# A Mamba-style and feed-forward sandwich on 8 cores: x cast to bf16 by its own load and normalized in place

## The edit

x is loaded by GpSimd's queue, which casts f32 to bf16 on the way, two tiles to a transfer, straight into ln1; before, SyncE's queue loaded it as f32 into 36 buffers. The bf16 copies for the statistics (xc, on three engines) are gone: TensorE reads ln1. In quarter 0 the squares are split between ScalarE and VectorE. The norm works in place in ln1 on four tiles to an instruction, with r1 and mr1 read with a stride of zero across the tiles; GpSimd does none of it any more. Quarters 2 and 3 have their statistics one slot later (in slots 2 and 3), their norm is cut in two parts around the chain of slots 2 and 3, and slot 5 waits for quarters 2 and 3 one after the other. The loads of the constants move to SyncE's queue, and x, the weight slabs and dtw (in two parts) are issued in another order.

```diff
-            g.dma_start(chanv[:, :], chanv_h).then_inc(q_cn, 16)
...
+            def x_load(g8):
+                Q, j = g8 // 8, g8 % 8
+                g.dma_start(x_tiles(Q, 2 * j, 2), bass.AP(x_h.tensor, 2 * j * 128 * L + Q * HW,
+                                                          [[L, 128], [128 * L, 2], [1, HW]])).then_inc(q_x[g8], 16)
...
+            for g8 in range(8):
+                x_load(g8)
+            slab_load(0)
             g.wait_ge(v_cn, 1)
...
-            g.wait_ge(q_x[8], 16)
-            slab_load(0)
-            g.wait_ge(v_m1, 4)
-            g.dma_start(dtwst[:, :], dtw_h).then_inc(q_dtw, 16)
+            for g8 in range(8, 16):
+                x_load(g8)
+            g.dma_start(dtwst[:, 0:640], dtw_h[:, 0:640]).then_inc(q_dtw, 16)
             slab_load(1)
-            g.wait_ge(t_q1, 32)
             slab_load(2)
-            for i in range(32, 36):
-                cast_x(i)
-            g.wait_ge(t_in, 1)
+            for g8 in range(16, 24):
+                x_load(g8)
             slab_load(3)
-            for i in range(36, 56):
-                cast_x(i)
-
-            g.wait_ge(v_u1, 48)
+            for g8 in range(24, 32):
+                x_load(g8)
             slab_load(4)
-            for i in range(56, 64):
-                cast_x(i)
-            for j in range(8):
-                i = 49 + 2 * j
-                g.wait_ge(v_m1, 16)
-                if j >= 2:
-                    g.wait_ge(p_ln1, j - 1)
-                g.tensor_mul(bk(u1p, j % 2), xs[XSLOT[i]][:, :], r1[:, :]).then_inc(p_u1, 1)
-                g.wait_ge(p_u1, j + 1)
-                g.tensor_sub(bk(ln1[1], 2 * (2 * j + 1) + 1), bk(u1p, j % 2), mr1[:, :]).then_inc(p_ln1, 1)
+            g.dma_start(dtwst[:, 640:NC * 128], dtw_h[:, 640:NC * 128]).then_inc(q_dt2, 16)
...
         def sy(y):
-            for i in range(64):
-                Q, d = i // 16, i % 16
-                if XPREV[i] >= 0:
-                    y.wait_ge(v_u1, XPREV[i] + 1)
-                y.dma_start(xs[XSLOT[i]][:, :], x_h[d * 128:(d + 1) * 128, Q * HW:(Q + 1) * HW]).then_inc(q_x[XSLOT[i]], 16)
+            y.dma_start(chanv[:, :], chanv_h).then_inc(q_cn, 16)
...
# TensorE: statistics, two tiles to a step
+            def stats(g8):
...
+                t.wait_ge(q_x[g8], 16)
+                for e in range(2):
+                    t.matmul(bank(2), ones_bf[:, :], bk(ln1[Q // 2], 2 * (2 * j + e) + Q % 2),
+                             start=(j == 0 and e == 0), stop=(j == 7 and e == 1))
...
                 for k in range(ND):
-                    if s == 0 and k < ND - 2:
-                        stat1(18 + k)
-                    t.wait_ge(v_ln1, 16 * s + k + 1)
+                    t.wait_ge(v_ln1, 4 * s + k // 4 + 1)
...
                     first_slot(0)
+                    for g8 in range(8, 16):
+                        stats(g8)
                     first_slot(1)
-                elif n < 3:
-                    i0 = 16 * (n + 1)
+                elif n < 4:
+                    g0 = 8 * n
...
                     if n == 5:
-                        t.wait_ge(v_ln1, 56)
-                        t.wait_ge(p_ln1, 8)
-                    proj(pj, slab, 0, h, (0, 1)).then_inc(t_in, 1)
+                        t.wait_ge(v_ln1, 12)
+                        proj(pj, slab, 0, h, (0,))
+                        t.wait_ge(v_ln1, 16)
+                        proj(pj, slab, 0, h, (1,)).then_inc(t_in, 1)
...
# VectorE
-                for e, d in enumerate(range(0, ND, 2 if Q == 3 else 1)):
...
-                    v.tensor_mul(bk(u1, e % 2), xs[XSLOT[i]][:, :], r1[:, :]).then_inc(v_u1, 1)
-                    v.wait_ge(v_u1, j + 1)
-                    v.tensor_sub(bk(ln1[Q // 2], 2 * d + Q % 2), bk(u1, e % 2), mr1[:, :]).then_inc(v_ln1, 1)
+                for c in range(c0, c1):
+                    four = x_tiles(Q, 4 * c, 4)
+                    v.tensor_mul(four, four, over_tiles(r1, 4)).then_inc(v_u1, 1)
+                    v.wait_ge(v_u1, 4 * Q + c + 1)
+                    v.tensor_sub(four, four, over_tiles(mr1, 4)).then_inc(v_ln1, 1)
...
-            norm1(0)
-            norm1(1)
+            for Q in range(2):
+                stat_math(Q)
+                norm_tiles(Q, 0, 4)
             for n in range(NS):
                 taps(n)
+                if n in (3, 4):
+                    norm_tiles(n - 1, 0, 2)
                 if n >= 1:
                     chain(n - 1)
-                if n in (1, 2):
-                    norm1(n + 1)
+                if n in (3, 4):
+                    norm_tiles(n - 1, 2, 4)
+                if n in (2, 3):
+                    stat_math(n)
```

More of the change, by code:

```diff
@@ L55, in conv_before @@
     return sum(4 if SLOTS[m][1] == 0 else 6 for m in range(n))
[L59 to L62, removed]
 UNITS = []
@@ L174, in build_nc @@
         q_cn, q_dtw = sem("q_cn"), sem("q_dtw")
-        q_x = [sem(f"q_x{j}") for j in range(36)]
+        q_x = [sem(f"q_x{j}") for j in range(32)]
+        q_dt2 = sem("q_dt2")
         q_in = [sem(f"q_in{j}") for j in range(5)]
@@ L193, in build_nc @@
         v_ut, t_ft, s_ft = sem("v_ut"), sem("t_ft"), sem("s_ft")
-        v_xc, v_cn, v_m1, v_u1, v_ln1 = sem("v_xc"), sem("v_cn"), sem("v_m1"), sem("v_u1"), sem("v_ln1")
+        v_sq1, v_cn, v_m1, v_u1, v_ln1 = sem("v_sq1"), sem("v_cn"), sem("v_m1"), sem("v_u1"), sem("v_ln1")
         v_cv, v_drv, v_scan, v_car = sem("v_cv"), sem("v_drv"), sem("v_scan"), sem("v_car")
@@ L201, in build_nc @@
         v_ra2, v_fa = sem("v_ra2"), sem("v_fa")
-        s_xc, s_cn, s_sq1, s_m1, s_tap = sem("s_xc"), sem("s_cn"), sem("s_sq1"), sem("s_m1"), sem("s_tap")
+        s_cn, s_sq1, s_m1, s_tap = sem("s_cn"), sem("s_sq1"), sem("s_m1"), sem("s_tap")
         s_e, s_dt, s_dk, s_X, s_gth = sem("s_e"), sem("s_dt"), sem("s_dk"), sem("s_X"), sem("s_gth")
@@ L208, in build_nc @@
         p_id, v_w43 = sem("p_id"), sem("v_w43")
-        p_xc, p_u1, p_ln1, p_tr = sem("p_xc"), sem("p_u1"), sem("p_ln1"), sem("p_tr")
+        p_tr = sem("p_tr")
         t_q1, t_in, t_dt, t_gate = sem("t_q1"), sem("t_in"), sem("t_dt"), sem("t_gate")
@@ L260, in build_nc @@
         xs5 = at("xs5", 2 * 5 * HW, BF16, 173)
-        xc = at("xc", 4 * HW, BF16, 183)
-        xsq = at("xsq", 4 * HW, BF16, 187)
+        xsq = at("xsq", 8 * HW, BF16, 3)
         m1 = at("m1", HW, F32, 191)
@@ L267, in build_nc @@
         mr1 = at("mr1", HW, BF16, 196)
[L268 to L273, removed]
         rr = at("rr", TH, BF16, 161)
@@ L314, in bk, with x_tiles, over_tiles @@
             return t[:, i * HW:(i + n) * HW]
+        def x_tiles(Q, d, n):
+            v = ln1[Q // 2][:, :].rearrange("p (d s c) -> p d s c", s=2, c=HW)
+            return v[:, d:d + n, Q % 2, :]
+        def over_tiles(t, n):
+            return bass.AP(t, 0, [[HW, 128], [0, n], [1, HW]])
         def bks(t, i, step, base=0, total=None):
@@ L362, in gp, with slab_load @@
         def gp(g):
-            g.dma_start(chanv[:, :], chanv_h).then_inc(q_cn, 16)
-            g.dma_start(gsc[:, :], gsc_h).then_inc(q_cn, 16)
-            g.dma_start(usc[:, :], usc_h).then_inc(q_cn, 16)
-            g.dma_start(dsc[:, :], dsc_h).then_inc(q_cn, 16)
+            def x_load(g8):
+                Q, j = g8 // 8, g8 % 8
+                g.dma_start(x_tiles(Q, 2 * j, 2), bass.AP(x_h.tensor, 2 * j * 128 * L + Q * HW,
+                                                          [[L, 128], [128 * L, 2], [1, HW]])).then_inc(q_x[g8], 16)
+            def slab_load(cc):
+                g.dma_start(slabs[cc % 5][:, 0:D], win_h[cc]).then_inc(q_in[cc % 5], 16)
+                g.dma_start(slabs[cc % 5][:, D:2 * D], wgt_h[cc]).then_inc(q_gt[cc % 5], 16)
+            for g8 in range(8):
+                x_load(g8)
+            slab_load(0)
             g.wait_ge(v_cn, 1)
@@ L369, in gp @@
                             channel_multiplier=-1).then_inc(p_id, 1)
-            def slab_load(cc):
-                g.dma_start(slabs[cc % 5][:, 0:D], win_h[cc]).then_inc(q_in[cc % 5], 16)
-                g.dma_start(slabs[cc % 5][:, D:2 * D], wgt_h[cc]).then_inc(q_gt[cc % 5], 16)
[L375 to L378, removed]
-            g.wait_ge(q_x[8], 16)
-            slab_load(0)
-            g.wait_ge(v_m1, 4)
-            g.dma_start(dtwst[:, :], dtw_h).then_inc(q_dtw, 16)
+            for g8 in range(8, 16):
+                x_load(g8)
+            g.dma_start(dtwst[:, 0:640], dtw_h[:, 0:640]).then_inc(q_dtw, 16)
             slab_load(1)
-            g.wait_ge(t_q1, 32)
             slab_load(2)
-            for i in range(32, 36):
-                cast_x(i)
-            g.wait_ge(t_in, 1)
+            for g8 in range(16, 24):
+                x_load(g8)
             slab_load(3)
-            for i in range(36, 56):
-                cast_x(i)
-            g.wait_ge(v_u1, 48)
+            for g8 in range(24, 32):
+                x_load(g8)
             slab_load(4)
-            for i in range(56, 64):
-                cast_x(i)
```

(135 more changed lines are left out.)

## The computation

```python
# x: (8, 2048, 2048) f32
x = x + _layernorm(attn(_layernorm(x)))     # norm over channels, no gain or bias
x = x + _layernorm(ffn(_layernorm(x)))

def attn(h):
    proj = h @ in_proj_w.T                  # 2048 -> 4096
    gate = sigmoid(h @ gate_proj_w.T)
    conv = silu(conv_b + causal 4-tap convolution of proj along the sequence)
    X = conv.reshape(B, L, 64, 64)
    dt = softplus(einsum('blhp,hp->blh', X, dt_w) + dt_b)
    s_t = exp(dt * A) * s_(t-1) + dt * Bp * X      # scan along the sequence
    y = Cp * s + Dp * X
    return (y * gate) @ out_proj_w.T

def ffn(h):                                 # weights rounded to fp8, 2048 -> 6144 -> 2048
    return qmm(silu(qmm(h, gate_w)) * qmm(h, up_w), down_w)
```

## The kernel as it stood

| what | before |
|---|---|
| time, median of 3 runs | 3440.18 us (3429.67 to 3970.84) |
| span of the profiled execution, slowest core (core 5) | 3438.1 us |
| spans of the 8 cores | 3417.9 to 3438.1 us |
| TensorE busy | 3220.8 us, 94% |
| VectorE busy | 2555.2 us, 74% |
| ScalarE busy | 1082.8 us, 31% |
| GpSimd busy | 362.0 us, 11% |
| chain that ended last | PE 70%, DVE 10%, DMA 9%, issue 5%, ACT 3% |
| DMA, software queue | 43,680 packets, 282.31 MB |
| DMA, hardware queue | 121,392 packets, 265.33 MB |

### Profiler output for the unedited kernel

How to read it: one execution, slowest core, us unless ns; L and a number is a source line. 1 busy time by engine, 2 the same in 40 slices (tenths; PEclk the granted TensorE clock), 3 DMA queues, 4 the chain that set the end, 5 groups by cost and what they waited for, 6 DMA issues and landing times.

```text
span 3438.1 us, 47369 instructions; the slowest of 8 cores (3417.9 to 3438.1 us)
## 1 busy us (share of the span) xinstructions
PE 3220.8 (94%) x14580; PEld 1428.5 (42%) x14580; DVE 2555.2 (74%) x3508; ACT 1082.8 (31%) x1203; POOL 362.0 (11%) x514
## 2 busy tenths in 40 slices
PE   5789998999997997888999999999999999999996
PEld 1334443444443443333444444444444444444442
DVE  5777767777776676666777897777688877767775
ACT  3556665666663122212112210111321111101124
POOL 1410000000000120110010001100200000020010
PEclk7889999999999999999999999999999999999998
DMA  8336997878756689776788898653733552372253
GB/s 210 73 59 105 135 143 100 115 98 116 99 107 240 220 262 263 243 228 150 129 163 251 179 185 227 202 117 123 263 135 134 185 190 86 111 257 86 86 192 139
DMA packets 165314, 550.67 MB, mean 160 GB/s; under 512 B 16256, under 2 KB 59312, under 8 KB 128976
## 3 DMA queue, kind: packets, MB, share of 16 engines
q0 software_dynamic: 43680, 282.31, 40.9%
q1 hardware_dynamic: 121392, 265.33, 23.4%
HBM read 512.97 MB, written 179.31 MB: 201 GB/s over the span
## 4 chain that ended last, share of the span: by engine, by line
PE 70%; DVE 10%; DMA 9%; issue 5%; ACT 3%; SPq 1%; POOL 1%; another core or an unknown queue 1%; DVEq 0%; ACTq 0%; POOLq 0%
PE pp L762 49%; PE pp L677 18%; DMA cxs<-eo 4%; DMA XA<-eoL 2%; DMA atb<-ats 2%; DVE cbuf L1118 1%; DVE u L1105 1%; DMA parts<-pbuf 1%; DMA xs<-x 1%; PE pp L770 1%; POOL o L443 1%; DVE drv L1139 1%; PE pp L704 1%; DVE sb L1370 1%; DVE tb L1322 1%
## 5 line engine op out<-in xcount | busy, mean ns | idle before, releaser
L677 PE MATMUL pp<-ln,slab 128*128 128x512 bf16 x4032 | 891.1, 382 | 25.5 <-DVE tails L1121 25.3
L677 PEld LDWEIGHTS pp<-ln,slab 128*128 128x128 bf16 x4032 | 396.5, 98 | 509.7 <-issue 40.7
L762 PE MATMUL pp<-XA,W 128*128 128x512 bf16 x1792 | 431.9, 385 | 38.7 <-DVE tb L1322 33.2
L762 PE MATMUL pp<-XA,wr 128*128 128x512 bf16 x1792 | 429.1, 383 | 20.7 <-DMA XA<-eoL 7.8
L1011 ACT ACTIVATE tb<-pp 128x512 f32<-128x512 f32 x176 | 104.7, 595 | 917.0 <-PE pp L762 916.0
L1118 DVE SCALAR_TENSOR_TENSOR cbuf<-pp,chanv_s,cbuf 128x1021 f32<-128x1021 f32 (+2 forms) x192 | 245.9, 1281 | 129.1 <-ACT cbuf L958 115.0
L762 PEld LDWEIGHTS pp<-XA,W 128*128 128x128 bf16 x1792 | 173.5, 99 | 266.1 <-issue 71.6
L762 PEld LDWEIGHTS pp<-XA,wr 128*128 128x128 bf16 x1792 | 176.2, 99 | 238.9 <-issue 33.4
L762 PE MATMUL pp<-XB,W 128*128 128x512 bf16 x1024 | 248.9, 387 | 23.8 <-DVE tb L1322 23.3
L762 PE MATMUL pp<-XB,wr 128*128 128x512 bf16 x1024 | 245.8, 382 | 14.6 <-DVE XB L1394 10.4
L417 POOL DMA_DIRECT2D wr<-w8s x144 | 78.2, 543 | 1348.2 <-PE pp L762 1295.4
(11 more groups left out here) (156 smaller groups left out, 4006.4 us busy)
## 6 DMA issues: line engine op xcount, KB each, us to landing
wr<-w8s POOLq DMA_DIRECT2D x144, 1024.0 KB, 5.3
parts<-pbuf SPq DMA_DIRECT2D x48, 1024.0 KB, 7.6
rbuf<-parts SPq DMA_DIRECT2D x96, 512.0 KB, 5.6
w8s<-wf POOLq DMA_DIRECT2D x72, 512.0 KB, 11.5
wr<-wo16s POOLq DMA_DIRECT2D x32, 1024.0 KB, 7.4
xs<-x SPq DMA_DIRECT2D x64, 256.0 KB, 10.6
slab<-win POOLq DMA_DIRECT2D x32, 512.0 KB, 8.1
slab<-wgt POOLq DMA_DIRECT2D x32, 512.0 KB, 10.8
```

What stands on the lines that cost most here:

```text
L677: last = t.matmul(pp[pj][:, s * HW:(s + 1) * HW], slab[:, col + k * 128:col + (k + 1) * 128], bk(ln1[h], 2 * k + s), start=(k == 0), stop= ...
L762: last = t.matmul(bnk, wt[:, col + k * 128:col + (k + 1) * 128], block(p, k), start=(start and k == 0), stop=(stop and k == 7), skip_group ...
```

## On the chip

Run time went down by 1.0%.

The changed kernel takes 3401.53 us (median of 4 runs, lowest 3392.77), where the kernel before takes 3436.76 us (lowest 3429.67); the ratio is 0.9898, with a 95% interval of 0.9872 to 0.9925. So it is about 35 us faster, and clear of the noise.

What follows compares the result with a forecast made beforehand. TensorE was taken as the limit from 183.65 us on, with x's arrival and VectorE's norm holding it before. The sum 183.65 + 17.7 - 167 = 34 us saved went with a forecast of 3405 us, range 3385 to 3428.

Steps and rivals of the forecast that it cites:

- Two instructions on four tiles in place of eight, 10 us a quarter: VectorE's norm of x: two instructions on 128x2048 bf16, 1.22 us each, replace eight, so a quarter costs 10 us.
- The rival: VectorE's norm: stride-zero operand takes about 2.3 us for 2048 columns; with x arriving half as fast, about 3450 us; no separate chance.
- the 18 us a quarter for the kernel before: VectorE's norm before the change: 16 steps of 1.13 us for each quarter of x, 18 us each.
- x arrives in about 16 us a quarter, quarter 1 at 43 us: Loads at the start: 16 us a quarter of x; quarter 0 in at 19 us, slab 0 at 27, quarter 1 at 43.
- the wait for x that ended at 48.05 us: Start of the kernel before: the last tile of the second quarter of x is in at 48.05 us.
- 43 + 8 + 10 + 2 = 63 us for the end of slot 0: Slot 0: quarter 1 in at 43, statistics and arithmetic 8, norm 10, then 2 more; ends at 63 us, 19 us earlier.
- TensorE is released in slot 5 at about 167 us, with 17.7 us more work done: Middle of slot 5's first projection: wait ends at about 167 us, one slot and a quarter further than at 183.65 us.
- the forecast's sum: Release of TensorE before and after: 183.65 + 17.7 - 167 = 34 us saved.
- The slow restart is paid in both kernels and left out: TensorE behind the long wait: 32 matmuls took 9.81 us, where 64 take 13.81 later; paid in both kernels, not counted.
- No change beyond 2%: Whole kernel time: chance 0.95 of within 2%, 0.03 of faster by over 2%, 0.02 of slower.

## Looking back

### Why the prediction was right, and where its steps were not

The forecast was 3405 us, and 3401.5 us was measured. The main cause is the one that it rests on: TensorE runs without a break only once x has come in and VectorE has normalized it, and what is won there is kept. At the same dt matmul (a pair of them stands in each slot) the changed kernel is 34.6 us ahead early in the slots and 36.7 us ahead at the last one; the runs differ by 35 us. That the number came within 4 us is luck in part, though: errors that the forecast made on either side cancelled, as told below.

What the 34.6 us are made of:

| part | how it was measured | us |
|---|---|---|
| x cast by its load and the new order of the transfers (arrival and a bf16 multiply) | put into the kernel before alone | 20.5 won |
| GpSimd no longer normalizes beside VectorE | put in on top of that | 6.5 won |
| four tiles to an instruction | undone in the changed kernel | 15.1 won |
| statistics and norm of quarters 2 and 3 one slot later, norm cut around the chain | undone in the changed kernel | 10.4 lost |
| the rest, as the difference | not tried by itself | 2.9 won |

The parts were measured on different kernels, so the last line also holds what they do to each other. It holds too that the bf16 copies are gone, which on GpSimd had slowed VectorE's norm of quarter 2 (17.6 us with them, 13.9 us without, for the same 16 single steps). The first line joins two edits: the last tile of quarter 1 landed at 53.8 us before and at 43.0 us with both, but in the kernel before dtw and slab 1, 4 MB read, went ahead of it, and the cast itself made the reading no faster (last section). So most of that arrival is likely owed to the order; no run parts the two.

- *Two instructions on four tiles in place of eight, 10 us a quarter.* Right: 1.22 us each and 9.9 us a quarter, and with single tiles in bf16 it is 13.9 us. The rival, that the operand with stride zero loses the bf16 rate (2.3 us), did not come about. But the 18 us a quarter for the kernel before, read in quarter 1, do not hold for quarter 3: there GpSimd took half of the steps, VectorE's own came every 2.8 us, and the norm lasted 23 us.
- *x arrives in about 16 us a quarter, quarter 1 at 43 us.* Near enough: quarter 0 was in at 22.0 us (19 forecast), slab 0 at 27.6 (27) and quarter 1 at 42.5 (43). The forecast took the wait for x that ended at 48.05 us in the kernel before for the last tile of quarter 1. It was the eighth of 16: nine pairs of statistics matmuls for that quarter still follow it in the trace, and the last tile landed at 53.8 us.
- *43 + 8 + 10 + 2 = 63 us for the end of slot 0.* The number was right (64.1 us) by luck, the chain was not. The arrival of quarter 1 does not set it: TensorE takes the statistics of quarter 1 only behind the first half of slot 0, from 40.3 us and without waiting for a transfer. From there, statistics and their arithmetic took 11.9 us and not 8, so that a start 3 us too late and a term 4 us too small cancelled. What sets the end is quarter 0 and its norm, which released slot 0's first matmul at 31.1 us; slab 0 had been in for 3.5 us. It has to be: with slab 0 loaded behind quarter 1, slot 0 started at 40.6 us and ended at 73.1 us, 9 us later.
- *TensorE is released in slot 5 at about 167 us, with 17.7 us more work done.* Right: 168.9 us, and the wait of 20.6 us stands where it was forecast, behind a norm cut in two around VectorE's chain. By the forecast's sum that is 32.5 us saved; 34.6 were measured at the sixth dt pair.
- *The slow restart is paid in both kernels and left out.* That holds for the last wait alone. Over the whole stretch up to the sixth dt pair the clock was not alike: a mean granted clock of 0.82 to 0.84 before and 0.87 to 0.89 after, and TensorE busy some 13 us less for the same matmuls. That went with the fewer stops; the forecast names no such gain.
- *What the forecast did not see.* It took the release time of the kernel before as given and asked only what the new order yields. So it missed that the new place of quarters 2 and 3 (one slot later, with the norm cut in two) is a loss: with them back in slots 1 and 2 and their norm in one piece, TensorE was 10.4 us further at the same matmul, and the kernel took 3384.5 us in the median (by time alone the two kernels are not parted). There quarter 3's norm ends at 137 us, ahead of slot 4; in the changed kernel it starts only at 150.3 us, behind the taps of slot 4. It also missed that GpSimd's half of quarter 3's norm slowed VectorE: with x in bf16 a pair came every 2.59 us beside GpSimd and every 0.87 us alone, so that giving it all to VectorE made it shorter and won 6.5 us.
- *No change beyond 2%.* Right: 1.0%, since only the first 200 us can be shortened, and TensorE was at work in 126 of them.

### What to carry to other kernels

A saving ahead of the point from which the limiting engine runs without a long wait was worth its full length here, though 3200 us of kernel followed. Find that point first, and compare kernels at one numbered instruction just behind it: the 8 cores agreed there to 3 to 5 us, which parts effects of 6 us where the times scatter by 10 or more. Two edits that go in together, as the cast and the order of the transfers did here, share their gain until a run has one without the other. Take a bundle of edits apart even if it is faster: here one of them cost 10 us. Work handed to GpSimd to relieve VectorE can make both slower: here 16 steps took 20.7 us on the two and 14 us on VectorE alone.

### What the runs showed of the hardware that was not expected

- VectorE and GpSimd slowed each other on two-input instructions out of SBUF (bf16, 128x512): 8 pairs on each took 20.7 us, where VectorE alone did all 16 in 14 us.
- A load that casts f32 to bf16 writes half as much as a plain one, but x was read no faster for it. In the first 50 us these are the rows of the two kernels (the last two columns are the DMA's busy share and GB/s written):

```profile
0.00:50.00 50.00, 21.21 (x58) 6.93 (x59) 26.67 (x58) 21.79 (x38) 5.51 (x14) 0.79 0.96 233
```

```profile
0.00:50.00 50.00, 27.38 (x95) 9.18 (x96) 17.70 (x25) 15.27 (x17) 30.08 (x49) 0.89 1.02 144
```

The first is before, the second after. Nearly all that the second writes is half of what it reads, so it reads about 2 x 144 = 288 GB/s (an estimate). Before, four slab halves, dtw and some constants were in by then; without the constants these are 3.1 MB more read than written, or 63 GB/s on top of 233: about 296 GB/s (an estimate too).
